# An eight-core decoder layer: parameter rows fetched as columns, an output bias by a one-row product, and another order of pieces and stages

**Trace summary.** One profiled execution on the slowest core, in us unless ns is written; L12 is line 12 of the kernel. 1 busy time (PEld: TensorE's weight loads), 2 busy tenths in 40 slices (PEclk: granted clock), 3 DMA queues, 4 the chain that ended last, 5 costly groups with the idle time before them and its releaser, 6 DMA issues.

```text
span 151.5 us, 2492 instructions; the slowest of 8 cores (149.0 to 151.5 us)
## 1 busy us (share of the span) xinstructions
PE 145.2 (96%) x980; PEld 129.5 (85%) x980; DVE 79.8 (53%) x119; ACT 72.5 (48%) x154; POOL 17.7 (12%) x23
## 2 busy tenths in 40 slices
PE   5999999999999999999999999999998999999992
PEld 5579997989899869987998899889987997788861
DVE  0123028884336591864573386256048899813572
ACT  3130435626167855815671774184316999530110
POOL 2013000195030030003000200300400000000100
PEclk9999999999999999999999999999999999999999
DMA  4999999999999999999999999999999700000001
GB/s 105 165 279 375 316 319 342 364 328 318 329 346 361 334 341 359 333 325 337 329 332 351 344 324 320 352 326 341 321 324 350 277 17 2 0 0 0 4 0 69
DMA packets 7645, 39.26 MB, mean 259 GB/s; under 512 B 1233, under 2 KB 1489, under 8 KB 3538
## 3 DMA queue, kind: packets, MB, share of 16 engines
q1 hardware_dynamic: 7634, 39.10, 77.5%
HBM read 38.84 MB, written 0.26 MB: 258 GB/s over the span
## 4 chain that ended last, share of the span: by engine, by line
PE 75%; DMA 13%; ACT 4%; DVE 3%; issue 2%; SPq 1%; DVEq 0%; ACTq 0%
PE bank L430 31%; DMA ffn_w<-in_w_lora_b 8%; PE bank L464 8%; PE bank L456 8%; PE bank L458 7%; DMA raw<-in_weights 5%; PE bank L518 4%; PE bank L504 4%; PE bank L353 3%; PE bank L539 2%; ACT high L612 2%; PE bank L363 1%; PE bank L384 1%; ACT probs L631 1%; DVE ot_lo L768 1%
## 5 line engine op out<-in xcount | busy, mean ns | idle before, releaser
L744 DVE TENSOR_TENSOR low<-raw,high 128x1024 fp32r<-128x1024 f32 x32 | 39.4, 1256 | 17.9 <-ACT high L612 17.8
L612 ACT CAST high<-raw 128x1024 fp32r<-128x1024 f32 x32 | 32.4, 1046 | 11.0 <-DMA raw<-in_weights 7.1
L430 PE MATMUL bank<-ctx_raw,raw 128*128 128x128 f32 x256 | 32.6, 285 | 0.3 <-DMA raw<-in_weights 0.3
L430 PEld LDWEIGHTS bank<-ctx_raw,raw 128*128 128x128 f32 x256 | 31.6, 200 | 0.9 <-issue 0.5
L430 PE MATMUL bank<-cross_t,raw 128*128 128x128 f32 x256 | 30.1, 275 | 0.0
L430 PEld LDWEIGHTS bank<-cross_t,raw 128*128 128x128 f32 x256 | 29.5, 192 | 0.2
L335 POOL TENSOR_TENSOR bias<-bias,mask_add 128x512 f32<-128x512 f32 x8 | 11.2, 1406 | 64.3 <-DMA bias<-in_pos_bias 64.3
L631 ACT ACTIVATE probs<-probs,neg_max 128x128 f32<-128x128 f32 x32 | 12.5, 393 | 3.5 <-DVE neg_max L755 3.5
L456 PE MATMUL bank<-high,ctx_hi 128*128 128x512 f32 x32 | 14.1, 441 | 0.0
L458 PE MATMUL bank<-high,ctx_lo 128*128 128x512 f32 x32 | 12.6, 395 | 0.0
L456 PE MATMUL bank<-high,ot_hi 128*128 128x512 f32 x28 | 11.5, 412 | 0.2 <-DVE ot_lo L768 0.2
(11 more groups left out here) (125 smaller groups left out, 168.1 us busy)
## 6 DMA issues: line engine op xcount, KB each, us to landing
raw<-in_weights SPq DMA_DIRECT2D x31, 1024.0 KB, 17.4
bias<-in_pos_bias SPq DMA_DIRECT2D x8, 256.0 KB, 15.6
raw<-in_weights SPq DMA_DIRECT2D x2, 512.0 KB, 7.9
ffn_w<-in_w_base SPq DMA_DIRECT2D x1, 1024.0 KB, 18.3
qkv_w<-in_w_qkv SPq DMA_DIRECT2D x1, 768.0 KB, 7.7
ffn_w<-in_w_routed SPq DMA_DIRECT2D x1, 272.0 KB, 9.2
ctx_raw<-in_ctx_t SPq DMA_DIRECT2D x1, 256.0 KB, 2.8
x_rows<-in_x SPq DMA_DIRECT2D x1, 256.0 KB, 7.5
```

The costliest lines, as they stand in the source:

```text
L430: ins = pe.matmul(to[:, cols(head)], raw[s][:, C * c + P * head:C * c + P * (head + 1)], of[:, cols(c)], start=c == 0 and head == 0, stop= ...
L612: act.copy(high_part[n % HIGH_RING][:, at], raw[i % RAW_RING][:, at]).then_inc(hi_ready, 1)
L744: dve.tensor_tensor(low_part[s][:, at], raw[s][:, at], high_part[n % HIGH_RING][:, at].bitcast(F32), ALU.subtract).then_inc(lo_ready, 1)
```

**Starting point.**

| what | value |
|---|---|
| time, median of 3 runs | 152.49 us (152.43 to 152.54) |
| profiled execution, its own time | 153.41 us |
| span of the profiled execution, slowest core | 151.5 us (cores 149.0 to 151.5) |
| PE (TensorE matmul) busy | 145.2 us, 96% |
| PEld (TensorE weight load) busy | 129.5 us, 85% |
| DVE (VectorE) busy | 79.8 us, 53% |
| ACT (ScalarE) busy | 72.5 us, 48% |
| POOL (GpSimd) busy | 17.7 us, 12% |
| bytes moved by DMA | 39.26 MB, mean 259 GB/s |

**Task.**

```
x = x + own_attention(layernorm(x))            # one head of 128, keys from x itself
    # qkv = h @ Wqkv + bqkv; softmax(q k^T / sqrt(128)) v; @ Wo + bo
x = x + cross(layernorm(x), ctx, mask)         # 32 heads of 128, D = 512
    # h = rmsnorm(hidden) * ln_weight
    # q = h @ w_q.T, k = ctx @ w_k.T, v = ctx @ w_v.T
    # softmax(q k^T + position_bias, masked) v; @ w_out.T; plus hidden
x = x + ffn(layernorm(x))                      # base product plus top-2 of 8 LoRA experts, rank 16
# x and ctx: (8, 128, 512) float32; w_q, w_k, w_v: (4096, 512); w_out: (512, 4096)
```

**Change tried.** The three biases of the own attention are fetched as columns (three transfers of 128 numbers), and the norm's weight as four. The value bias is added where the weighed values are copied, per partition; the own softmax is therefore normalised before it is turned. The output bias is one product of one row, ahead of the product with `wo`. The norm's weight is a scale per partition in the copy of `cross_t`, and both roots of the second norm come from one instruction of GpSimd. K0 is one transfer, directly behind ctx. All K and Q pieces are still native; the code for splitting them isn't reached. The lists of pieces and stages are new.

```diff
 PIECES = [
-    ("K", 0), ("K", 1), ("V", 0), ("K", 2), ("V", 1), ("Q", 0), ("V", 2), ("K", 3), ("Q", 1), ("V", 3), ("O", 0),
-    ("K", 4), ("Q", 2), ("V", 4), ("O", 1), ("K", 5), ("Q", 3), ("V", 5), ("O", 2), ("K", 6), ("Q", 4), ("V", 6),
-    ("O", 3), ("K", 7), ("Q", 5), ("V", 7), ("Q", 6), ("Q", 7), ("O", 4), ("O", 5), ("O", 6), ("O", 7),
+    ("K", 0), ("K", 1), ("V", 0), ("K", 2), ("V", 1), ("Q", 0), ("V", 2), ("K", 3), ("Q", 1), ("Q", 2), ("K", 4),
+    ("K", 5), ("V", 3), ("Q", 3), ("O", 0), ("O", 1), ("V", 4), ("Q", 4), ("V", 5), ("O", 2), ("V", 6), ("Q", 5),
+    ("O", 3), ("K", 6), ("V", 7), ("Q", 6), ("K", 7), ("Q", 7), ("O", 4), ("O", 5), ("O", 6), ("O", 7),
 ]
-FFN_FROM = 25
+FFN_FROM = 22
+BIAS_AFTER = [5, 8, 13, 13, 12, 17, 26, 22]
 TENSOR_ORDER = [
-    ("warm_up", 6, False), ("given",), ("project", "K", 0, 0), ("warm_up", 5, True), ("own_rows",),
-    ("project", "K", 0, 1), ("own_qkv",), ("own_scores",), ("project", "K", 1, 0), ("own_turn",),
-    ("project", "K", 1, 1), ("own_weigh",), ("project", "V", 0, 0), ("own_out",), ("project", "V", 0, 1),
-    ("project", "V", 0, 2), ("project", "K", 2, 0), ("project", "K", 2, 1), ("cross_rows",), ("project", "V", 1, 0),
+    ("warm_up", 12, False), ("project", "K", 0, 0), ("project", "K", 0, 1), ("own_rows",), ("warm_up", 0, True),
+    ("own_qkv",), ("own_scores",), ("project", "K", 1, 0), ("own_turn",), ("project", "K", 1, 1), ("own_weigh",),
+    ("project", "V", 0, 0), ("project", "V", 0, 1), ("own_out",), ("project", "V", 0, 2), ("project", "K", 2, 0),
+    ("project", "K", 2, 1), ("cross_rows",), ("project", "V", 1, 0), ("project", "V", 1, 1), ("project", "V", 1, 2),
...
# SyncE: transfers
-            sp.dma_start(given_row[:, :], given_rows[:, 2 * P:]).then_inc(given_loaded, 16)
             sp.dma_start(ctx_raw[:, :], ctx_t).then_inc(ctx_loaded, 16)
-            sp.dma_start(raw[0][:, 0:HALF_PIECE], weights[0][:, 0:HALF_PIECE]).then_inc(first_half_loaded, 16)
+            fetch(0)
             sp.dma_start(x_rows[:, :], x).then_inc(x_loaded, 16)
-            sp.dma_start(raw[0][:, HALF_PIECE:PIECE], weights[0][:, HALF_PIECE:PIECE]).then_inc(raw_loaded[0], 16)
-            for part in range(2):
-                sp.dma_start(b_qk[:, part:part + 1],
-                             given_rows[0:1, cols(part)].rearrange("o d -> d o")).then_inc(b_qk_loaded, 16)
+            for c in range(3):
+                sp.dma_start(b_cols[:, c:c + 1], given_rows[0:1, cols(c)].rearrange("o d -> d o")).then_inc(
+                    b_cols_loaded, 16)
             sp.dma_start(qkv_w[:, :], w_qkv).then_inc(qkv_loaded, 16)
             fetch(1)
             fetch(2)
+            sp.dma_start(b_o_row[:, :], given_rows[0:1, QKV:QKV + C]).then_inc(wo_loaded, 16)
             sp.dma_start(wo[:, :], w_o).then_inc(wo_loaded, 16)
             fetch(3)
+            for c in range(KC):
+                at = slice(QKV + C + P * c, QKV + C + P * (c + 1))
+                sp.dma_start(ln_cols[:, c:c + 1], given_rows[0:1, at].rearrange("o d -> d o")).then_inc(
+                    ln_cols_loaded, 16)
...
# GpSimd
-            def biased():
-                pool.wait_ge(given_ready, 1)
-                pool.wait_ge(x_loaded, 16)
-                pool.tensor_tensor(x_biased[:, :], x_rows[:, :], b_o, ALU.add).then_inc(x_biased_ready, 1)
...
# TensorE
-            def given_spread():
-                pe.wait_ge(ones_ready, 1)
-                pe.wait_ge(given_loaded, 16)
-                for to, at in GIVEN_PARTS:
-                    ins = pe.matmul(to[:, 0:at.stop - at.start], ones[0:1, :], given_row[:, at], start=True, stop=True)
-                ins.then_inc(given_done, 1)
             def own_out():
                 pe.wait_ge(own_ot_ready, 1)
-                pe.wait_ge(wo_loaded, 16)
-                pe.matmul(OUT[:, :], own_ot[:, :], wo[:, :], start=True, stop=True).then_inc(own_out_done, 1)
+                pe.wait_ge(wo_loaded, 32)
+                pe.wait_ge(ones_ready, 1)
+                pe.matmul(OUT[:, :], ones[0:1, :], b_o_row[:, :], start=True, stop=False)
+                pe.matmul(OUT[:, :], own_ot[:, :], wo[:, :], start=False, stop=True).then_inc(own_out_done, 1)
...
# ScalarE
             def cross_rows():
                 act.wait_ge(rows_turned, 2)
-                act.copy(cross_t[:, :], SPARE[:, :]).then_inc(cross_t_ready, 1)
+                act.wait_ge(ln_cols_loaded, 64)
+                for c in range(KC):
+                    ins = act.activation(cross_t[:, cols(c)], SPARE[:, cols(c)], ACT.Identity,
+                                         scale=ln_cols[:, c:c + 1])
+                ins.then_inc(cross_t_ready, 1)
...
# VectorE
             def cross_norm():
                 dve.wait_ge(rstd_ready, 2)
+                dve.tensor_scalar(rows[:, :], acc[:, :], mean_var[:, 0:1], rstd[:, 2:3], ALU.subtract,
+                                  ALU.mult).then_inc(rows_ready, 1)
+            def hidden_rows():
+                dve.wait_ge(rstd_ready, 2)
                 dve.tensor_scalar(hidden[:, :], acc[:, :], mean_var[:, 0:1], rstd[:, 0:1], ALU.subtract,
                                   ALU.mult).then_inc(hidden_ready, 1)
-                dve.wait_ge(hidden_ready, 1)
-                dve.wait_ge(given_ready, 1)
-                dve.scalar_tensor_tensor(out=rows[:, :], in0=hidden[:, :], scalar=rstd[:, 1:2], in1=ln_w,
-                                         op0=ALU.mult, op1=ALU.mult).then_inc(rows_ready, 1)
```

More of the change, by code:

```diff
@@ L43 @@
 SPLIT_NO = {piece: n for n, piece in enumerate(SPLIT)}
+TURNS = [piece for piece in SPLIT if piece[0] in "QK"]
+TURN = {piece: t for t, piece in enumerate(TURNS)}
 RAW_RING = 8
@@ new lines @@
+    ("project", "V", 2, 2), ("project", "K", 3, 0), ("project", "K", 3, 1), ("turn_probs", 0), ("project", "Q", 1, 0),
+    ("weigh", 0), ("project", "Q", 1, 1), ("project", "Q", 2, 0), ("scores", 1), ("project", "Q", 2, 1),
+    ("project", "K", 4, 0), ("project", "K", 4, 1), ("scores", 2), ("turn_probs", 1), ("project", "K", 5, 0),
+    ("weigh", 1), ("project", "K", 5, 1), ("project", "V", 3, 0), ("project", "V", 3, 1), ("project", "V", 3, 2),
+    ("project", "Q", 3, 0), ("turn_probs", 2), ("project", "Q", 3, 1), ("weigh", 2), ("project", "O", 0, 0),
@@ new lines @@
+    ("scores", 3), ("project", "O", 0, 1), ("project", "O", 0, 2), ("project", "O", 1, 0), ("project", "O", 1, 1),
+    ("project", "O", 1, 2), ("project", "V", 4, 0), ("project", "V", 4, 1), ("turn_probs", 3), ("project", "V", 4, 2),
+    ("weigh", 3), ("project", "Q", 4, 0), ("project", "Q", 4, 1), ("project", "V", 5, 0), ("project", "V", 5, 1),
+    ("scores", 4), ("project", "V", 5, 2), ("project", "O", 2, 0), ("project", "O", 2, 1), ("project", "O", 2, 2),
+    ("project", "V", 6, 0), ("turn_probs", 4), ("project", "V", 6, 1), ("project", "V", 6, 2), ("weigh", 4),
@@ new lines @@
+    ("project", "Q", 5, 0), ("project", "Q", 5, 1), ("project", "O", 3, 0), ("scores", 5), ("project", "O", 3, 1),
+    ("project", "O", 3, 2), ("project", "K", 6, 0), ("project", "K", 6, 1), ("project", "V", 7, 0),
+    ("project", "V", 7, 1), ("turn_probs", 5), ("project", "V", 7, 2), ("weigh", 5), ("project", "Q", 6, 0),
+    ("project", "Q", 6, 1), ("project", "K", 7, 0), ("scores", 6), ("project", "K", 7, 1), ("project", "Q", 7, 0),
+    ("project", "Q", 7, 1), ("project", "O", 4, 0), ("project", "O", 4, 1), ("scores", 7), ("turn_probs", 6),
@@ L81 @@
+    ("ffn_ones",), ("weigh", 6), ("project", "O", 4, 2), ("project", "O", 5, 0), ("project", "O", 5, 1),
+    ("project", "O", 5, 2), ("turn_probs", 7), ("project", "O", 6, 0), ("weigh", 7), ("project", "O", 6, 1),
+    ("project", "O", 6, 2), ("last",), ("ffn",),
 ]
 SCALAR_ORDER = [
-    ("ctx",), ("given",), ("own_rows",), ("take", "K", 0), ("own_qkv",), ("own_scores",), ("own_turn",),
-    ("high", 0, 0), ("high", 0, 1), ("own_weigh",), ("take", "K", 1), ("take", "V", 0), ("high", 1, 0),
-    ("high", 1, 1), ("take", "K", 2), ("cross_rows",), ("take", "V", 1), ("high", 2, 0), ("high", 2, 1),
@@ L96 @@
-    ("turn_probs", 6), ("weigh", 6), ("turn_probs", 7), ("weigh", 7), ("ffn",),
+    ("ctx",), ("take", "K", 0), ("own_rows",), ("own_qkv",), ("own_scores",), ("high", 0, 0), ("own_turn",),
+    ("high", 0, 1), ("take", "K", 1), ("own_weigh",), ("take", "V", 0), ("high", 1, 0), ("high", 1, 1),
+    ("take", "K", 2), ("cross_rows",), ("take", "V", 1), ("high", 2, 0), ("high", 2, 1), ("take", "Q", 0), ("exp", 0),
+    ("take", "V", 2), ("take", "K", 3), ("turn_probs", 0), ("weigh", 0), ("take", "Q", 1), ("exp", 1),
@@ new lines @@
+    ("take", "Q", 2), ("high", 3, 0), ("high", 3, 1), ("take", "K", 4), ("turn_probs", 1), ("weigh", 1), ("exp", 2),
+    ("take", "K", 5), ("high", 4, 0), ("take", "V", 3), ("high", 4, 1), ("high", 5, 0), ("turn_probs", 2),
+    ("high", 5, 1), ("take", "Q", 3), ("high", 6, 0), ("high", 6, 1), ("weigh", 2), ("exp", 3), ("high", 7, 0),
```

(140 more changed lines are left out.)

57 lines of the change are left out of this document (9 added, 48 removed).

**Effect.** Change in run time: +3.0%.

The changed kernel is slower: its time is 1.0297 of the time before, 95% interval 1.0235 to 1.0359. It took 156.19, 156.91 and 157.51 us, against 152.46 us (median) for the kernel before on the same chip.

A forecast was written before the change was run, and what follows sets the result against it. The prediction took TensorE to bound the kernel. Its terms, -1.4 us (start), +0.9 (output bias product) and -0.8 (new order), summed to -1.3 us, giving 151.2 us, range 149.3 to 153.0.

The forecast's parts named there:

- the term for the new order: New order of pieces and stages: gives back 0.6 us of TensorE idle time at 90 to 120 us and hidden waits; -0.8 us.
- A wait of the new order: Part of the strongest way to slower, with no gain at the start; sum 153.3 us; slower had a chance of 0.23.
- The start: Start of the kernel, up to the product of q, k and v: an earlier dense part, counted as 1.4 us saved.
- K0 at the full rate: At the start: higher rate outlives the gap, K0 takes about 3.7 us, q, k and v start at about 14.5; 2.4 saved.
- K0 at the lower one: At the start: higher rate not reached or lost in the gap, K0 takes up to 7.5 us, nothing saved.
- The bias product: Output bias in TensorE's busy stretch: one added product of 512 columns, +0.9 us, from a like product of 0.86 us.
- The tail: End of the kernel: forecast as untouched, with no term in the sum.

**Why the prediction was wrong.**

**What was predicted.** A gain of 1.3 us, to 151.2 us with a range of 149.3 to 153.0: 1.4 us from an earlier start, 0.9 us lost to the product of the output bias, 0.8 us won from the new order. The kernel got slower instead, by 3.0% (156.19 to 157.51 us, against 152.46).

**The main cause.** SyncE's queue was held up. SyncE issues all transfers in the order of its list. The new table `BIAS_AFTER` says behind which weight piece the position bias of each group is asked for, and it puts bias 4 behind piece 12 and bias 7 behind piece 22. There are three bias buffers, so each has to wait there until VectorE has used an older bias, for 18.8 us and for 13.6 us, and nothing behind it is asked for meanwhile. The waits of this kind went from 24.9 to 39.1 us, and the DMA engines ran dry at 52 to 56 us (8 GB/s in the worst 2 us) and at 91 to 97 us (0 GB/s), where they had moved over 300 GB/s. With the table of bias places alone changed (`[5, 8, 9, 14, 17, 18, 22, 26]`), the changed kernel took 150.96 us, 0.9892 of the kernel before. So the places cost about 4.1%, some 6 us (1.0297 / 0.9892, each against the kernel before on its own chip), and everything else in the change is a gain of 1.1%. With only bias 4 moved, to behind piece 17, it took 1.0134 of before, and with only the places of bias 6 and 7 swapped 1.0112: each leaves one of the two holes. And with bias 4 asked for four pieces earlier, the old kernel itself went from 152.61 to 154.11 us.

**The step that failed.** It is the term for the new order. The prediction counted it as 0.8 us won, from idle time of TensorE and hidden waits, on the ground that TensorE was busy for 59.4 of 60 us. It put the price of the new places of the bias transfers in SyncE's list at nothing, and gave no reason for it. The runs showed about 6 us lost there. "A wait of the new order" was named as a way to slower, but without a size, in a sum that ended at 153.3 us, below the 156.19 us of the fastest execution.

**How the lost transfers became lost time.** On the slowest core TensorE stayed busy through both holes, and stopped about 15 us behind the first: idle for 2.8 us at 70.7 us. Then its products took about twice their time, with a granted clock of 0.53 for the next 3.5 us. So this stall cost its idle time and, by an estimate from that clock (0.47 of 3.5 us), about 1.6 us of what followed it. In the Trainium skill, the page "TensorE: Matmul & The Clock Gate", Part 1, says that "the default state is throttled, and activity releases the throttle"; this trace agrees, with the 0.53 behind the stall and 1.00 ahead of it.

Behind the second hole TensorE was idle for another 1.5 us, at 113.6 us, where VectorE had waited 6.7 us for feed-forward weights that stood behind bias 7. Together that is 5.9 us. From the start of Q0 (the first Q piece) to the turning of the last rows the slowest core took 6.5 us more than that of the kernel with the bias places changed (111.1 against 104.6 us).

The cores differ in how far the holes reach them. The three that stalled for 1.9 to 2.8 us behind the first hole show a granted clock of 0.53 to 0.58 at 73.5 to 77 us, and ended at 154.4 to 155.6 us. On the fastest core SyncE waited for 38.0 us too, but the first hole was over by about 54 us (306 GB/s in the next 2 us), and around the second it still moved 206 GB/s in the worst 2 us. It had no stall behind the start and ended at 148.1 us. The time is that of the slowest core.

**The start: right in its number by luck.** 1.4 us were forecast and 1.2 us came (q, k and v at 15.70 instead of 16.89 us). The forecast lay between two cases, K0 at the full rate (3.7 us, 2.4 us saved) and K0 at the lower one (7.5 us, nothing saved), and on the slowest core neither held. Behind the gap of 2.6 us ahead of K0 the granted clock was 0.50, at 8.9 to 11.0 us, but it came back within K0, which took 5.4 us. One other core of the same run, with a gap of 1.73 us, did have the first case: K0 took 3.81 us and q, k and v started at 13.77 us. With twenty identity products in place of twelve, TensorE was busy up to 0.8 us ahead of K0, and K0 took 3.81 us.

**The bias product: undersized.** 0.9 us were forecast for the one-row product of the output bias. In the chain that ended last its two matmuls took 1.05 us, and the product with `wo` behind them 1.06 instead of 0.86 us, 1.25 us together. That eats the earlier start: Q0 began at 34.27 us, against 34.26 us before. With the product left out, the stretch from the product of q, k and v to Q0 took 17.27 instead of 18.56 us. The ratio to the kernel before fell by 0.8%, which fits, though on another chip and with intervals that overlap.

**The rest of the order: a gain, roughly of the forecast size.** With the table of bias places changed, the slowest core's TensorE took 104.6 us from the start of Q0 to the turning of the last rows (33.74 to 138.36 us), against 107.0 us before (34.26 to 141.28). That is 2.4 us, but the cores of one run differ by up to 2.5 us in span, and that slowest core was the longest of the execution before by 1.4 us. The medians of the eight cores lie 1.4 us apart (104.2 and 105.6 us by the timeline), where 0.8 was forecast. Which exchange of stages brings it wasn't tried.

**The tail: right.** It was forecast as untouched. From the turning of the last rows to the end of the span it took 10.2 us before (141.28 to 151.5) and 10.2 us after (145.39 to 155.6).

**What to carry to other kernels.**

A queue that issues transfers is an engine with an order like any other: when its list changes, follow it too, and ask for every wait in it what stands behind it and could already go. A prefetch that is placed early isn't early if its buffer comes free late; it belongs behind the last transfer that can start before the buffer does. A wait of a queue costs nothing as long as enough has been issued to keep the DMA engines busy, so the length of a wait alone doesn't tell its price. The old kernel waited 10.7 us for a bias buffer (87.5 to 98.2 us) and the DMA engines moved 298 GB/s or more in each 2 us of it; with bias 4 asked for early it waited 10.9 us, and they fell to 90 GB/s at 54 to 56 us. Look at the rate of the DMA engines in and behind the wait, and look for the price well behind the hole, at the slowest core.

**What the runs showed of the hardware.**

The granted clock of the profile doesn't tell all of the rate of the products at the start. In the kernel before, the window from 9.0 to 12.7 us shows a granted clock of 1.00:

```profile
9.00:12.70 3.70, 3.70 (x17) 3.70 (x18) 2.32 (x4) 1.01 (x3) 1.80 (x2) 1.00 1.04 353
```

Yet 16 matmuls took 3.76 us there and 1.95 us at 15.11 us. In the kernel after, the same matmuls at about the same slow rate stand under a granted clock of 0.50 (8.9 to 11.0 us). Why the two records differ wasn't tested. At the start, the mean length of equal matmuls is the safer reading.

Also, the work behind the 4.2 us of one-row products (from 4.53 us) in the kernel before still ran at half of the full rate, until about 14.6 us.
